# Value products issued in pairs of steps in a fused attention and mixture-of-experts kernel

**Profiler page.** One profiled execution on the slowest core, in us unless ns is written; L12 is line 12 of the kernel. 1 busy time (PEld: TensorE's weight loads), 2 busy tenths in 40 slices (PEclk: granted clock), 3 DMA queues, 4 the chain that ended last, 5 costly groups with the idle time before them and its releaser, 6 DMA issues. The chain is left out here.

```text
span 1141.3 us, 21805 instructions
## 1 busy us (share of the span) xinstructions
PE 1059.7 (93%) x7040; PEld 771.9 (68%) x7040; DVE 691.3 (61%) x1380; ACT 701.2 (61%) x1448; POOL 405.6 (36%) x406
## 2 busy tenths in 40 slices
PE   2789899998989999889999999985999999999997
PEld 2675566665656666556666666543888888888886
DVE  7576856656676566485665666636455555555542
ACT  2457678676766786667867868764444445445443
POOL 4234415324243253241533533213233333333332
PEclk9699999999989999899999999997999999999999
DMA  1001000001000000100000000003001101101000
GB/s 69 1 2 39 2 2 3 2 2 41 2 1 2 2 3 2 40 2 1 3 2 2 21 1 21 2 2 134 38 1 57 55 0 55 55 0 55 19 15 24
DMA packets 9445, 22.27 MB, mean 20 GB/s; under 512 B 2048, under 2 KB 3712, under 8 KB 9088
## 3 DMA queue, kind: packets, MB, share of 16 engines
q1 hardware_dynamic: 9344, 21.00, 5.2%
HBM read 12.60 MB, written 4.19 MB: 15 GB/s over the span
## 5 line engine op out<-in xcount | busy, mean ns | idle before, releaser
L895 DVE TENSOR_REDUCE maxima<-ring 128x1 f32<-128x512 f32 (+3 forms) x590 | 363.7, 657 | 199.9 <-PE ring L398 197.8
L636 ACT ACTIVATE prob<-scores 128x512 f32<-128x512 f32 (+2 forms) x624 | 327.8, 572 | 114.9 <-PE scores L420 112.1
L420 PE MATMUL scores<-q_t,k_t 128*128 128x512 f32 (+3 forms) x768 | 251.5, 392 | 9.1 <-issue 7.3
L398 PE MATMUL ring<-k_t,q_t 128*128 128x512 f32 (+3 forms) x744 | 237.9, 376 | 7.6 <-DVE maxima L895 7.3
L771 POOL TENSOR_SCALAR_AFFINE_SELECT prob<-prob 128x512 f32<-128x512 f32 x128 | 81.4, 636 | 347.1 <-ACT prob L636 346.1
L420 PEld LDWEIGHTS scores<-q_t,k_t 128*128 128x128 f32 x768 | 128.0, 193 | 101.8 <-ACT prob L636 76.0
L437 PE MATMUL u_ps<-prob,v_one 128*32 128x512 f32 (+3 forms) x1536 | 164.5, 501 | 0.4 <-ACT u_sb L608 0.2
L398 PEld LDWEIGHTS ring<-k_t,q_t 128*128 128x128 f32 x744 | 136.9, 196 | 37.1 <-DVE maxima L895 25.9
L1418 POOL TENSOR_TENSOR h<-h 128x512 f32<-128x512 f32 x64 | 83.0, 1297 | 214.2 <-ACT h L1340 214.2
L1544 DVE TENSOR_TENSOR h_lo<-h,h_hi 128x512 fp32r<-128x512 f32 x64 | 54.5, 851 | 124.1 <-ACT h_hi L1347 124.1
L1336 ACT ACTIVATE h<-h_ps,bias_in 128x512 f32<-128x512 f32 x64 | 44.0, 688 | 107.3 <-PE h_ps L1234 107.3
(11 more groups left out here) (192 smaller groups left out, 2013.7 us busy)
## 6 DMA issues: line engine op xcount, KB each, us to landing
q_t<-max_t SPq DMA_DIRECT2D x256, 2.0 KB
y_dram<-y_sb SPq DMA_DIRECT2D x16, 256.0 KB, 2.0
a_in<-attn SPq DMA_DIRECT2D x7, 512.0 KB, 3.2
f_x_in<-x_dram SPq DMA_DIRECT2D x7, 512.0 KB, 3.9
x_work<-x_dram SPq DMA_DIRECT2D x3, 1024.0 KB, 5.1
x_work<-x_dram SPq DMA_DIRECT2D x3, 512.0 KB, 3.4
w_in_raw<-w_in_dram SPq DMA_DIRECT2D x1, 1024.0 KB, 5.0
w_out_raw<-w_out_dram SPq DMA_DIRECT2D x1, 1024.0 KB, 7.3
```

The source lines that it names most:

```text
L398: last = nc.tensor.matmul(out, a, k, start=t == 0, stop=t == len(todo) - 1, skip_group_check=True)
L420: last = nc.tensor.matmul(scores[:, a % SCORE_BANKS, c * w:(c + 1) * w], k_t[:, g % 2, slab, parity, kt * P:(kt + 1) * P], q_t[:, g % 2, s ...
L636: nc.scalar.activation(prob[:, e % P_RING, p0:p1, s0:s1, 0:w], scores[:, a % SCORE_BANKS, 0:many * w].rearrange("p (a s w) -> p a s w", a= ...
L895: nc.vector.tensor_reduce(maxima[qb][:, slot - KPB * qb, h0:h0 + many], bank(where, "max", m)[:, 0:many * w].rearrange("p (s w) -> p s w", ...
```

**Timings so far.**

| what | before |
|---|---|
| median of 3 runs | 1141.01 us (1139.13 to 1146.7) |
| span of the profiled execution | 1141.3 us |
| TensorE busy | 1059.7 us (93%) |
| VectorE busy | 691.3 us (61%) |
| ScalarE busy | 701.2 us (61%) |
| GpSimd busy | 405.6 us (36%) |
| value products (L437), busy | 164.5 us, 1536 instructions |

**Task.**

```python
# per sequence and head, l and m run over 1024 tokens, d over 16 features
q, k = layernorm(q, gq, bq), layernorm(k, gk, bk)
scores = einsum('nhld,nhmd->nhlm', q, k)
scores = where(causal, scores, -1e30)
attn = softmax(scores)
out = einsum('nhlm,nhmd->nhld', attn, v)      # the value products
x = x + out.reshape(4, 1024, 256) @ Wo.T + bo
x = x + mixture(layernorm(x))                 # 8 experts, top 2
```

**Change tried.** Before, every step issues one `pv_step`, that of two steps earlier. After, an even step issues none, and an odd step issues two, one behind the other: that of three steps earlier and that of two steps earlier. What is computed, the buffers and the order of the value products among themselves stay as they were. ScalarE, GpSimd and VectorE keep their lists.

```diff
 LAG = 2
+PV_BATCH = 2
...
                     score_step(n, g, e, 2, 3)
                     for m in chunks[1:2]:
                         max_chunk(n + 1, g1, m, where)
-                    if e >= LAG:
-                        pv_step(n, g, e - LAG)
-                    elif not first:
-                        pv_step(n - 1, (g - 1) % GROUPS, NSTEP + e - LAG)
+                    if e % PV_BATCH == PV_BATCH - 1:
+                        for back in range(LAG + PV_BATCH - 1, LAG - 1, -1):
+                            if e >= back:
+                                pv_step(n, g, e - back)
+                            elif not first:
+                                pv_step(n - 1, (g - 1) % GROUPS, NSTEP + e - back)
                     score_step(n, g, e, 3, 4)
```

**Predicted.** The prediction took TensorE to set the attention stage's pace: 19 to 26 us saved on passages, less 4 us for unevenness, net about -18 us, giving 1123 us, range 1110 to 1140.

**Effect.** The kernel now needs 0.86% more time.

The change made the kernel slower: 1150.42 us median (1146.17 to 1155.06) against 1141.01 us (1138.32 to 1146.7), seven executions each, a ratio of 1.0086 with a 95% interval of 1.0055 to 1.0116. That is 9.4 us more where 18 us less were forecast.

A forecast was written before the change was run, and what follows sets the result against it.

The forecast's parts named there:

- The saving on the value products: Attention stage's value products: 96 of 192 steps lose their own passage, 0.27 or 0.2 us each, 26 or 19 us.
- The step that failed is the first: Attention stage: TensorE, busy 95.65 of 100 us, sets the pace, so what it saves should come off the end.
- The charge for unevenness: Even steps ask ScalarE and VectorE for results faster; score and ring banks take up most of it; 4 us charged.
- The step that no wait becomes earlier: Value products: each runs at its old slot or one later, so no wait before one becomes earlier.
- The strongest way to the other side: Each pair leaves TensorE waiting for an exponential, 0.45 us unhidden: 43 lost, 22 gained, 1162 us; slower by over 1% 0.12.

**Why the prediction was wrong.**

**The saving on the value products came about.** The prediction said that two steps in a row need one passage from full-width products into the 32-column ones and out again instead of two, worth 0.2 to 0.27 us each, 19 to 26 us in all. The value products became 18.4 us shorter (164.5 to 146.1 us busy), just under the lower end. A unit has 12 slots, one for each step in TensorE's list; with pairs in slots 9 and 11 alone, where TensorE never waits, the unit became 0.52 us shorter, 0.26 us for each passage. The Trainium skill, in "TensorEngine Tiling (Array Packing)" under Key Properties, says that a change of the tiling mode drains TensorE. The trace agrees for the value products: they start 0.16 us after a mask product that other full-width products follow at 0.04 us. The turn (transposition) of the maxima has 32 columns too, and there the next full-width product starts 0.02 us behind it (402.15 and 402.17 us), so not every 32-column product shows a gap.

**The step that failed is the first: that TensorE sets the pace of the whole attention stage, so that what it saves comes off the end.** It was read from a busy time of 95.65 us in 100 us and from ScalarE's waits for scores. But busy time does not say what the end hangs on. A unit that repeats takes 43.22 us before the change. In 24.80 us of it, from slot 7 to the next slot 1, TensorE is busy throughout and sets the pace; in the other 18.42 us ScalarE and VectorE do to a large part. There the value products filled time in which TensorE would have waited, and so it looked busy (17.94 of 18.42 us).

**The main cause of the loss is one product that was moved out of such time.** Pairing puts the product of step 4 from slot 6, where ScalarE is late, into slot 7, where TensorE sets the pace. Two kernels that differ only in this (pairs in slots 1, 5, 9 and 11, and in slot 7 or not) took 1153.03 and 1139.91 us, 13.1 us apart, more than the whole loss of 9.4 us; at like granted clocks (0.969 to 0.971) they are as far apart, 1152.71 to 1155.41 us against 1141.07 to 1144.11 us. Slots 5 to 7 took 5.95 us with and without that product, while the stretch from slot 7 on grew from 23.48 to 24.31 us: the product was free before and costs 0.83 us after, in a unit that repeats. With pairs in slots 3 and 7 alone the same shows against the kernel before: slots 5 to 7 became only 0.10 us shorter (5.51 to 5.41), and the stretch from slot 7 on grew by 0.87 us (24.80 to 25.67).

**The same happens in slot 3, but there it is hidden.** The product of step 0 moves from slot 2 to slot 3, behind a wait for VectorE's maxima. With pairs in slots 3 and 7 alone this wait grew from 0.28 to 1.31 us and ended where it had ended before (7.61 and 7.60 us after the turn of the maxima in slot 1), and slots 1 to 5 took 13.52 us instead of 12.91. The pair in slot 1 delays the same stretch by another way: it stands ahead of scores that ScalarE needs, ScalarE's results reach VectorE 0.57 us later (6.67 us after that turn, 6.10 before), and with pairs in slots 1, 5, 9 and 11 the stretch took 13.47 us. With both it took 13.50 us: the two delays overlap and do not add up.

**The other terms, by unit.** From one kernel to the next: pairs in slots 9 and 11, -0.52 us (43.22 to 42.70); those in slots 1 and 5 as well, +0.20 (to 42.90); that in slot 7, +0.84 (to 43.74); that in slot 3, +0.03 (to 43.77). The pairs in slots 1 and 5 shorten the stretch from slot 7 to slot 1 by 0.76 us, and lengthen slots 1 to 5 by 0.55 and slots 5 to 7 by 0.41 us. The +0.03 holds only with the pair in slot 1 already there.

**The charge for unevenness was mis-sized.** The prediction gave it 4 us and trusted the three score banks and four ring banks to take up the rest. TensorE's idle time grew by 25 us: the wait for maxima in the ring banks from 7.3 to 21.2 us, that for exponentials from nothing to 11.5 us. It also put about 2 us of value products into every odd step; in slots 1 and 5 the pairs last 0.86 us. The step that no wait becomes earlier because each product runs at its old slot or later was true and beside the point: later was the cost, as the old slot was free.

**The strongest way to the other side was right in kind and wrong in place.** It had each of the 96 pairs leave TensorE waiting for an exponential, 0.45 us each. The trace has 18 such waits of 0.64 us (11.5 by 18), about one to a unit, in slot 6. With pairs in slots 3 and 7 alone the kernel took 1157.84 us (1155.55 to 1160.55), slower than with all six, so the loss is not spread over the pairs.

**Removing a wait did not remove its time.** The longest of the new waits, that for maxima in slot 3, looked like a cause. With the pair of slot 3 undone it fell to 7.3 us, and with one block of scores moved behind the pair to 6.6 us; yet the kernel took 1153.03 and 1153.63 us, and TensorE waited further down for the same maxima (6.4 and 7.1 us for GpSimd's split of them), since the pair in slot 1 still delayed them.

What stays open: what in slot 1 would have to stand ahead of the pair, as with the last scores alone moved ahead the kernel took 1156.04 us; and why none of ten executions with pairs in slots 9 and 11 alone had a granted clock over 0.973, when six of thirteen of the kernel before did. The gain of that kernel, 2.9 us in the medians and not told apart from none, is 7.6 us between executions at 0.968 to 0.969.

**What to carry to other kernels.**

Before a product is moved to save a change of mode, ask of its old place and its new one which engine sets the pace there; a product that stands where another engine is late is free, however busy it makes TensorE look, and moving it to a place that TensorE sets makes it paid. Cut a repeating loop at fixed marks and compare the stretches, since busy shares over many turns mix them. A wait that vanishes at one place and comes back at the next hangs on another engine's chain. Where undoing one part gains nothing, make that part alone: two delays in one stretch can overlap, and each hides the other.

**What had not been expected.**

Equal stretches of the same kernel, where the granted clock is full, repeat to about a tenth of a microsecond, while whole runs spread by 8.9 us (1146.17 to 1155.06). Most of that spread goes with the mean granted clock of the execution: with the change, those at 0.973 to 0.976 took 1146.17 to 1150.42 us, those at 0.966 to 0.970 took 1153.02 to 1155.06. Stretches therefore settled questions of 0.2 us in a unit that the times could not: pairs in slots 1 and 5 cost 0.20 us in a unit, while the two kernels' times are 1139.91 and 1139.47 us.
